# Ternary quantization of the second FFN weight: one chunk per query tile over both attention stages, its scaling on ScalarE

**Profiler page.** How to read it: one execution, slowest core, us unless ns; L and a number is a source line. 1 busy time by engine, 2 the same in 40 slices (tenths; PEclk the granted TensorE clock), 3 DMA queues, 4 the chain that set the end, 5 groups by cost and what they waited for, 6 DMA issues and landing times.

```text
span 4950.1 us, 35160 instructions; the slowest of 8 cores (4858.3 to 4950.1 us)
## 1 busy us (share of the span) xinstructions
PE 1820.0 (37%) x8500; PEld 920.1 (19%) x8500; DVE 3281.6 (66%) x4522; ACT 967.6 (20%) x1773; POOL 60.1 (1%) x116
## 2 busy tenths in 40 slices
PE   0046433166322210423333233322333323306999
PEld 0022111021100000312222112111121111203444
DVE  3313488722666776788888888888888888872333
ACT  2200122100111110323222222222222222210111
POOL 0000000000000000000000000000000000000000
PEclk9998776688665655666666666566565665658999
DMA  5521521112222214000010000000000100016443
GB/s 167 151 39 32 106 60 45 45 26 70 75 72 72 74 64 147 13 23 17 7 23 23 23 23 1 23 23 23 23 1 23 23 23 18 1 34 199 157 150 107
DMA packets 196433, 275.74 MB, mean 56 GB/s; under 512 B 64514, under 2 KB 132354, under 8 KB 194180
## 3 DMA queue, kind: packets, MB, share of 16 engines
q1 hardware_dynamic: 163716, 189.57, 13.0%
q0 software_dynamic: 14080, 41.95, 4.1%
q10 hardware_dynamic: 18432, 41.97, 2.2%
HBM read 196.86 MB, written 83.91 MB: 57 GB/s over the span
## 4 chain that ended last, share of the span: by engine, by line
DVE 38%; PE 12%; issue 4%; ACT 3%; DVEq 2%; DMA 1%; SPq 1%; ACTq 0%
DVE accb L870 6%; DVE maxM L962 5%; DVE vt L817 4%; DVE vt L810 4%; DVE rbuf L867 4%; DVE ubuf L933 3%; DVE dsb L860 3%; DVE hqst L873 3%; DVE zscr L837 2%; PE ps_c L1097 2%; PE ps_d L1106 2%; PE ps_s L1106 2%; PE ps_s L1097 2%; DVEq L57 2%; ACT vt L946 1%
## 5 line engine op out<-in xcount | busy, mean ns | idle before, releaser
L922 PE MATMUL ps_a<-xqF,tw 128*128 128x258 bf16 (+1 forms) x1024 | 216.5, 383 | 1027.5 <-DVE ubuf L933 773.8
L636 PE MATMUL ps_s<-kf,qf 128*128 128x512 bf16 x1024 | 289.4, 453 | 662.8 <-ACT disc L654 660.4
L946 ACT ACTIVATE vt<-ubuf,cbcol,cwcol 128x256 f32<-128x256 f32 x512 | 307.7, 601 | 919.9 <-DVE ubuf L933 890.2
L922 PE MATMUL ps_s<-xqF,tw 128*128 128x258 bf16 (+1 forms) x2048 | 317.4, 310 | 53.0 <-DVE ubuf L933 50.2
L922 PEld LDWEIGHTS ps_a<-xqF,tw 128*128 128x128 bf16 x1024 | 123.9, 129 | 1104.6 <-issue 1063.7
L870 DVE TENSOR_TENSOR accb<-accb,rbuf 128x2048 bf16<-128x2048 bf16 x256 | 313.6, 1225 | 19.7 <-issue 0.9
L810 DVE SCALAR_TENSOR_TENSOR vt<-ubuf,cwcol,vt 128x256 f32<-128x256 f32 x512 | 248.4, 485 | 83.6 <-issue 56.2
L817 DVE SCALAR_TENSOR_TENSOR vt<-ubuf,cwcol,vt 128x256 f32<-128x256 f32 x512 | 248.3, 485 | 40.2 <-issue 2.1
L636 PEld LDWEIGHTS ps_s<-kf,qf 128*128 128x128 bf16 x1024 | 113.3, 113 | 839.5 <-issue 762.4
L825 ACT ACTIVATE ubuf<-vt 128x256 f32<-128x256 f32 x512 | 213.7, 417 | 270.3 <-DVE vt L817 252.4
L969 PE MATMUL ps_c<-identf,maxM 128*128 128x128 f32 x64 | 19.1, 454 | 644.9 <-DVE maxM L962 644.9
(11 more groups left out here) (143 smaller groups left out, 3070.9 us busy)
## 6 DMA issues: line engine op xcount, KB each, us to landing
hqs<-hqst SPq DMA_DIRECT2D x16, 2048.0 KB, 9.3
wstage<-w1T SPq DMA_DIRECT2D x8, 2048.0 KB, 9.1
wstage<-w2T SPq DMA_DIRECT2D x32, 512.0 KB, 4.4
xres<-x_tm SPq DMA_DIRECT2D x32, 512.0 KB, 3.8
x1s<-x1t ACTq DMA_DIRECT2D x32, 512.0 KB, 2.7
q2st<-w2T POOLq DMA_DIRECT2D x32, 512.0 KB, 4.0
qstage<-w1T SPq DMA_DIRECT2D x8, 2048.0 KB, 9.8
xres<-x1s SPq DMA_DIRECT2D x32, 512.0 KB, 7.8
```

The source lines that it names most:

```text
L636: t.matmul(ps_s[kb][:, 0:KBW], qf[:, dc * S + qcol: dc * S + qcol + 128], kf[:, dc * S + kb * KBW: dc * S + (kb + 1) * KBW], start=(dc == ...
L922: lo=lo, hi=hi, w0=w0, W=W: t.matmul(bank[:, 0:W], tw[:, dc * H + hc * 128: dc * H + hc * 128 + 128], xqF[:, (par * DC + dc) * WW + (lo - w0):
L946: p.op("scalar", lambda sc, hc=hc: sc.activation(out=vt1[:, (hc % 4) * T1W2:(hc % 4) * T1W2 + T1], in_=ubuf[:, hc * T1W2 + 1:hc * T1W2 + 1 ...
```

**Old kernel.**

| what | us |
|---|---|
| measured, median of 2 runs | 4947.58 (4941.91 to 4953.24) |
| profiled execution, its own time | 4952.05 |
| its span, core 4, the slowest of 8 (4858.3 to 4950.1) | 4950.1 |
| VectorE busy | 3281.6 (66%) |
| TensorE busy | 1820.0 (37%) |
| ScalarE busy | 967.6 (20%) |
| GpSimd busy | 60.1 (1%) |
| first A3 stage, one query tile (start of L333 at 699.34 and at 726.66) | 27.3 |
| second A3 stage, one query tile (first L301 on ScalarE at 1501.41 and at 1542.20) | 40.8 |
| ScalarE ACTIVATE over 128x1024 f32 in A3 (L301, L345), one | 1.06 |
| first A3 stage: start of L401 on ScalarE's queue, and of L674 on VectorE, in one tile | 715.29 and 716.14 |

**Reference program.**

```python
def weight_quant(w):
    scale = 1.0 / jnp.clip(jnp.mean(jnp.abs(w)), 1e-05)
    return jnp.clip(jnp.round(w * scale), -1, 1) / scale

h = bit_linear(x, w1)                 # act_quant(x) @ weight_quant(w1).T
h = depthwise_conv1d(h, conv_w, conv_b)
h = _silu(h)
return bit_linear(h, w2)              # act_quant(h) @ weight_quant(w2).T
```

**Patch.** The buffers of the w2 chunks move from the second A3 stage to the whole attention part. A chunk is now emitted behind every query tile of both A3 stages (`W2K` is 1 with 32 chunks and 32 tiles) instead of two behind each tile of the second. The scaling moves from VectorE to ScalarE, as an Identity activation with the scale column, and VectorE waits for it. The load of even chunks gets a new semaphore: the loads count on `dW` and `gX` in place of `dG` and `dW`. The stages behind wait for these semaphores too.

```diff
+    def emit_w2q_chunk(p, c):
+        par = c % 2
+        lsems = (dW, gX)
+        ssems = (gg, gW)
+        if c == 0:
+            for cc in range(min(2, HC)):
+                p.op("gpsimd", lambda g, cc=cc: g.dma_start(
+                    out=q2st[:, (cc % 2) * D:(cc % 2 + 1) * D],
+                    in_=w2T[cc * 128:(cc + 1) * 128, :]),
+                    inc=lsems[cc % 2], k=16)
+                w2_ld[cc] = lsems[cc % 2].n
+        p.wait("scalar", lsems[par], w2_ld[c])
+        if c >= 1:
+            p.wait("scalar", vv, w2_z[c - 1])
+        p.op("scalar", lambda sc, par=par: sc.activation(
+            out=q2z[:], in_=q2st[:, par * D:(par + 1) * D],
+            func=AF.Identity, scale=wqcols[:, 1:2], bias=zcol[:, 0:1]),
+            inc=ssm)
+        w2_sz[c] = ssm.n
+        p.wait("vector", ssm, w2_sz[c])
...
-                p.wait("vector", lsems[par], w2_ld[c])
-                p.op("vector", lambda v, par=par: v.tensor_scalar(
-                    out=q2z[:], in0=q2st[:, par * D:(par + 1) * D],
-                    scalar1=wqcols[:, 1:2], scalar2=None, op0=ALU.mult))
...
-                    if s_i == NSEQ - 1:
-                        for c in (2 * qt, 2 * qt + 1):
-                            if c < HC:
-                                emit_w2q_chunk(p, c)
+                    for _ in range(W2K):
+                        if w2_next[0] < HC:
+                            emit_w2q_chunk(p, w2_next[0])
+                            w2_next[0] += 1
```

More of the change, by code:

```diff
@@ L144, in build_program @@
     c128 = sb("c128", (128, 1), F32)
+    zcol = sb("zcol", (128, 1), F32)
     gammaBC = sb("gammaBC", (128, D), F32)
@@ L176, in build_program @@
     gW = Sem(E(nc.semaphore("gW")))
+    gX = Sem(E(nc.semaphore("gX")))
     p = PB(nc, "P0")
@@ L201, in build_program @@
     p.op("vector", lambda v: v.memset(rowbuf[:], 0.0))
+    p.op("vector", lambda v: v.memset(zcol[:], 0.0))
     p.op("vector", lambda v: v.memset(wsmat[:], 0.0))
@@ L432, in build_program @@
     dGq = {}
+    q2st = attn_stack.enter_context(nc.sbuf_tensor("q2st", [128, 2 * D], F32))
+    q2z = attn_stack.enter_context(nc.sbuf_tensor("q2z", [128, D], F32))
+    t2st = attn_stack.enter_context(nc.sbuf_tensor("t2st", [128, D], BF16))
+    w2_ld, w2_z, w2_st, w2_sz = {}, {}, {}, {}
+    w2_next = [0]
+    def emit_w2q_chunk(p, c):
[18 more added lines that the diff above has]
+        p.wait("vector", ssm, w2_sz[c])
+        if c >= 1:
+            p.wait("vector", ssems[(c - 1) % 2], w2_st[c - 1])
+        p.op("vector", lambda v: v.tensor_scalar(
+            out=t2st[:], in0=q2z[:], scalar1=0.5, scalar2=None,
+            op0=ALU.is_ge))
+        p.op("vector", lambda v: v.scalar_tensor_tensor(
+            out=t2st[:], in0=q2z[:], scalar=-0.5, in1=t2st[:],
+            op0=ALU.is_le, op1=ALU.subtract), inc=vv)
+        w2_z[c] = vv.n
+        p.wait("gpsimd", vv, w2_z[c])
+        p.op("gpsimd", lambda g, c=c: g.dma_start(
+            out=t2q[c * 128:(c + 1) * 128, :],
+            in_=t2st[:]), inc=ssems[par], k=16)
+        w2_st[c] = ssems[par].n
+        if c + 2 < HC:
+            p.op("gpsimd", lambda g, cc=c + 2: g.dma_start(
+                out=q2st[:, (cc % 2) * D:(cc % 2 + 1) * D],
+                in_=w2T[cc * 128:(cc + 1) * 128, :]),
+                inc=lsems[par], k=16)
+            w2_ld[c + 2] = lsems[par].n
+    import math
+    W2K = max(1, math.ceil(HC / (NSEQ * NGRP * NQT)))
     def emit_A0(p, s_i):
@@ L682, in build_program @@
                     epi_q[qt] = (row0, par, sto, dep, ldsem)
-                    if s_i == NSEQ - 1:
-                        for c in (2 * qt, 2 * qt + 1):
-                            if c < HC:
-                                emit_w2q_chunk(p, c)
+                    for _ in range(W2K):
+                        if w2_next[0] < HC:
+                            emit_w2q_chunk(p, w2_next[0])
+                            w2_next[0] += 1
                 if s_i == NSEQ - 1:
-                    for c in range(2 * NGRP * NQT, HC):
-                        emit_w2q_chunk(p, c)
+                    while w2_next[0] < HC:
+                        emit_w2q_chunk(p, w2_next[0])
+                        w2_next[0] += 1
                 qt_last = NGRP * NQT - 1
@@ L768, in build_program @@
         p.wait("sync", dS, dS.n)
+        p.wait("sync", dW, dW.n)
+        p.wait("sync", gX, gX.n)
+        p.wait("sync", gg, gg.n)
+        p.wait("sync", gW, gW.n)
         def tgeom(i):
@@ L1134, in build_program @@
     p.wait("gpsimd", dW, dW.n)
+    p.wait("gpsimd", gX, gX.n)
     p.wait("gpsimd", gg, gg.n)
```

**Outcome.** Change in run time: -0.94%.

The changed kernel took 4904.74 us (median of 15 runs, 4899.84 to 4941.03) beside 4952.59 us for the kernel before (14 runs, 4941.91 to 5026.59). The ratio is 0.9906 with a 95% interval of 0.9882 to 0.993: faster by 0.9%, clear of the noise, and within 2%. The forecast was 4898 us.

The account below looks back on a forecast made before the run. It took VectorE to set the pace of both attention stages. From 4948 us it took 115 saved (24 + 90 + 5 - 4) and added 65 for the stall: 4898 us, between 4855 and 4942, 89% for within 2%.

Parts of the forecast that it names:

- the stall: Start of first attention stage: ScalarE and VectorE stop for chunk 0's load behind GpSimd's converting loads; 73 us, 65 net.
- the 34 counted: GpSimd's queue, first attention stage: eight wqT loads after 571 us, done at about 605.
- one judgement: GpSimd's queue during the stall: with VectorE idle, about 4.0 us for each of the eight wqT loads.
- The prediction's other case: GpSimd's queue, first attention stage: the loads keep their pace, and about 105 us are lost instead of 65.
- the mis-sized term: Both attention stages: scaling leaves VectorE, 24 us plus 5 us of issue gaps saved, less 4 us for hand-overs.
- 4 us for 32 hand-overs: Scaled chunks passing from ScalarE to VectorE: scaling nearly all hidden, so only 4 us added.
- store waits: Every second w2 chunk's wait for the store just before it goes away: 90 us saved.
- scaling and its gaps: VectorE's w2 work: scaling of 24 us goes to ScalarE, and 5 us of issue gaps go with it.
- its two large terms: Attention stages: 90 us of store waits saved, against a stall costing 65 us net.
- The prediction's 12 us more for a tile of the second stage: Kernel before: a second-stage tile takes about 12 us more than the first stage's 27.3 us, for w2 work.
- The strongest case on the other side: Loads for chunks 0 and 1 start early enough for no stall: about 4833 us; 8% for faster by over 2%.

**Why the prediction was right.**

The prediction was 4898 us and a gain of 50 us; measured were 4904.74 us and a gain of 48 us (ratio 0.9906, 0.9882 to 0.993).

**The main cause.** The changed kernel is faster because VectorE, which sets the pace of both attention stages, no longer waits for the store of a ternary w2 chunk before it may compute the next one. The kernel before spent 90.4 us on that in 16 waits on its slowest core. With two chunks behind one tile and one result buffer, the second chunk of each pair met the first one's store in flight; with one chunk a tile the store has a whole tile to land. Giving the kernel before a second result buffer, and nothing else, took the same wait away and brought 4855.22 us (ratio 0.9777, 0.9702 to 0.9852). The attention part of core 4 (both attention stages with the projection stage between them, from VectorE's first `atile<-wrowbc` to its first instruction of W1; 1345.7 us before and 1299.5 us after the change) became 88.4 us shorter by it.

**The stall that took more than half of it back.** The first chunk's load stands on GpSimd's in-order queue behind 16 converting loads for the next sequence. The prediction put the stall at 73 us, 65 net of a wait for scores that falls into it; the changed kernel's profile shows 68.15 us, and that wait of 7.6 us gone: about 61 net. Two errors met in the 73 us: from the last x load to the end of the wqT loads it took 38 us, not the 34 counted (the x load's own 5.5 us was left out), and from there to the scaled chunk 5 us, not 13. With the converting loads spread over the tiles, one behind each chunk, the kernel took 4839.85 us (ratio 0.9744, 0.9668 to 0.9819) and the attention part of core 4 was 60.6 us shorter than in the changed kernel.

**How fast GpSimd issues them.** The size of the stall rested on one judgement: that GpSimd would go at about 4.0 us for each wqT load, because VectorE stands still. It did. In the changed kernel the eight of them start between 566.51 and 594.86 us, 4.05 us apart, with VectorE idle. In the kernel before they start between 589.22 and 646.84 us, 8.2 us apart on average and with gaps of up to 17 us, while VectorE is at work. The first of them (core 4):

```profile
589.22 0.53 POOL L414 DMA_DIRECT2D wbuf<-wqT  x1 [17.50 <-issue]
593.73 0.53 POOL L414 DMA_DIRECT2D wbuf<-wqT  x1 [3.98 <-issue]
```

The direction agrees with the Trainium skill ("SBUF — State Buffer", section "SBUF: two separate sides"): GpSimd writes the descriptors of its own DMAs, and it is locked out of a port pair that it shares with VectorE while VectorE runs an instruction in a mode that uses two ports. The two traces show the two paces; none isolates which of VectorE's instructions, if any, cause the slow one, and VectorE at work does not always slow the queue: in the kernel before the last x loads still start 5.6 to 6.2 us apart (559.47, 565.62, 571.20), beside 5.5 us with VectorE idle, although VectorE works from 552.38 us on. If the skill's cause is the right one, the stall limits itself: what waits for the queue also makes it faster. The prediction's other case, the loads at their old pace and 105 us lost, did not come.

**The scaling on ScalarE: the mis-sized term.** The prediction took 29 us of scaling and gaps off VectorE and added 4 us for 32 hand-overs. The hand-overs cost 0.5 us each, 16 us in all: 84.0 us of waits for the scaled chunk less the 68.2 us of the first. The 1.06 us taken for the activation came from a Square over the same 1024 columns; the Identity with a scale column takes 1.24 us. It also starts only 0.7 us after the store of the quantized row is issued (722.15 after 721.46), a little over 0.3 us after that issue has ended. So VectorE, which is ready 1.6 us after the issue of that store, waits for it in every tile. The net gain of the scaling was about 13 us instead of 25. With the scaling put back on VectorE and the placement kept, the kernel took 4926.57 us (ratio 0.9927, 0.9889 to 0.9966), and the attention part was 17.1 us longer on core 4, and 10.9 to 20.2 us longer over the eight cores.

**A point that the prediction did not make.** The two parts do not add. With the scaling moved and the placement left as it was, the kernel took 4972.92 us (ratio 0.9991, 0.9952 to 1.0031): the wait for the store ends when it ends, and what is taken out ahead of it lengthens it, from 92.7 us of idle time to 127.1 us on the slowest core. The scaling is worth something only once the store wait is gone.

**A wait that the prediction left out.** In the first tile of the second attention stage, one w2 chunk instead of two no longer covers the time that TensorE needs for the next scores, and VectorE waits 5.2 us for them (core 4). Before the change it did not wait there (at most 0.6 us on any core).

**Its sum, term by term.** In us, on VectorE's path, core 4: store waits 90 predicted and 92.7 (with small gaps) gone; scaling and its gaps 29 and 29.3 gone; hand-overs 4 predicted and about 16 added; stall 65 predicted and about 61 net; the new wait for scores 0 predicted and 5 added. That makes 50 predicted and about 40 read. The attention part fell by 46.2 us on this core and by 36.4 to 52.3 us on cores 2 to 7, and the kernel by 48 us. The mechanism was right in its two large terms, but that the total came within 7 us is in part luck: it is closer than the terms are, and the difference between the 40 us of the terms and the 48 us measured lies in gaps and waits that neither the change nor the prediction deals with. (The prediction's 12 us more for a tile of the second stage is not in the sum; the two tiles in the table before differ by 13.5 us.) The strongest case on the other side, no stall and 4833 us, is what spreading the converting loads gave (4839.85 us).

**What to carry to other kernels.**

Before work is moved to hide a wait, look at what the wait is for. If it is a buffer's reuse, a second buffer may give the whole gain and adds no new dependence: here 2.2% (1.5 to 3.0%) for 2 KB more a partition, against 0.9% (0.7 to 1.2%) for rearranging two stages. When a load is moved to an earlier stage, read what already stands on the queue that issues it, and who, in order, stands behind it. When work that covered a wait is taken away, the wait comes back, as the 5.2 us for scores did. And an operation taken off the busiest engine pays only if it does not lie ahead of a wait that ends at its own time.

**What the runs showed of the hardware that was not expected.**

The same store took different times on different cores of one execution. In the kernel before, cores 0 and 1 waited 32.9 and 33.0 us for it, cores 2 to 7 from 88.5 to 96.0 us, although every core runs the same program on data of the same size. The waits of the second attention stage on core 0 and on core 4 (who waited, for what: us in total, times, longest):

```profile
DVE t2st L595 <- DMA t2q<-t2st: 32.9, 16, 2.1
```

```profile
DVE t2st L595 <- DMA t2q<-t2st: 90.4, 16, 7.9
```

The DMA issues between 1200 and 1860 us (KB each, median us to landing), again core 0 and then core 4, show where else the cores differ:

```profile
t2q<-t2st POOLq DMA_DIRECT2D x32, 256.0 KB, 2.3
...
xqs<-xqt ACTq DMA_DIRECT2D x16, 256.0 KB, 5.3
...
f1s<-cols ACTq DMA_DIRECT2D x16, 0.5 KB, 7.7
```

```profile
t2q<-t2st POOLq DMA_DIRECT2D x32, 256.0 KB, 2.5
...
xqs<-xqt ACTq DMA_DIRECT2D x15, 256.0 KB, 10.6
...
f1s<-cols ACTq DMA_DIRECT2D x15, 0.5 KB, 13.0
```

The row stores (`xqs` and the small `f1s`) issued just before the first w2 store of a tile land about 5 us later on the slow cores, and by VectorE's waits this w2 store too: 2.0 to 2.1 us of waiting for each of the 16 on core 0, 4.8 to 7.9 us on core 4 in all but the first. That first one, ahead of which no row store had been issued in the stage, was waited for only 2.1 us on core 4 as well. (The median over both w2 stores of a tile, 2.3 and 2.5 us in the lines above, does not show this: VectorE's waits are for the first of the two alone.) This suggests that the w2 store lands late where the row stores do; no run isolated it, and why they land late on some cores is open. The short waits go in pairs of cores, and the pair moves: with the scaling alone moved to ScalarE, cores 6 and 7 had the short waits, and in one more timed execution of the kernel before these two took 4870.9 and 4863.4 us and the other six 4935.7 to 4942.5 us.

It has a consequence for reading the result. On core 0 the attention part became longer by the change, 1297.0 us after 1282.2 us, and on core 1 1299.2 us after 1272.0 us, because these cores had only 33 us of store waits to lose and got the same stall. The kernel's time is that of the slowest core, so it fell all the same, and the spread of the cores shrank from 92 to 17 us. A prediction from the fastest core's trace would have had the wrong sign.
